# Moving margin copies, filter taps and two loads in the issue order of a two-layer window-attention kernel

## What was changed

- In the sync engine's program, strip 1's `xa` is loaded ahead of the stores of the last image pair.
- The margins of images 0 to 5 are copied at strip 26; those of images 6 and 7 after strip 32, with the wait for all copies behind them. Before, it was seven images at strip 30 and one after strip 32.
- The taps are loaded after strip 32's loads instead of ahead of strip 30's, in front of the last margin copies.
- In VectorE's program, strip 1's statistics stand behind both low parts of strip 0. The other strips keep their order.

```diff
+        EARLY = B - 2
+        FIRST = SPI * EARLY + 2
...
             load(xr, s_xr, 0, 0)
-            late.store_pair(sp, B // 2 - 1, late.tok, late.s_store)
             sp.wait_ge(s_norm[0], 1)
             load(xa, s_xa, 1, 0)
+            late.store_pair(sp, B // 2 - 1, late.tok, late.s_store)
             body(0, 0, None, 0)
             body(1, 0, 0, 0)
             sp.wait_ge(late.s_store, 16 * WIN * 2)
-            with sp.Fori(2, NS - 2) as i:
+            with sp.Fori(2, FIRST) as i:
                 body(i, 0, 0, 0)
-            sp.wait_ge(s_xo, 32 * (NS - 3))
-            repeat_margins(0, B - 1)
-            sp.wait_ge(s_dup, 48 * (B - 1))
-            for n in range(TAPS_EARLY):
-                late.load_taps(sp, n, late.tok, n * PIECE, late.s_taps)
+            sp.wait_ge(s_xo, 32 * SPI * EARLY)
+            repeat_margins(0, EARLY)
+            with sp.Fori(FIRST, NS - 2) as i:
+                body(i, 0, 0, 0)
+            sp.wait_ge(s_dup, 48 * EARLY)
             body(NS - 2, 0, 0, 1)
             body(NS - 1, 0, 0, 1)
             body(NS, 1, 0, 1)
+            for n in range(TAPS_EARLY):
+                late.load_taps(sp, n, late.tok, n * PIECE, late.s_taps)
             sp.wait_ge(s_xo, 32 * NS)
-            repeat_margins(B - 1, 1)
+            repeat_margins(EARLY, B - EARLY)
             sp.wait_ge(s_dup, 48 * B)
...
-                if more:
+                if more and la is not None:
                     xa_stats(i + 2)
                 if ln is not None:
                     front_lo(0)
...
                 if ln is not None:
                     front_lo(1)
+                if la is None and lm is None:
+                    xa_stats(1)
```

## What the kernel has to compute

```python
for i, (shift, mask) in enumerate(zip((0, 3), (None, MASK1))):
    sc = x
    x = _ln(x, ln1g, ln1b)
    if shift:
        x = jnp.roll(x, (-shift, -shift), axis=(1, 2))
    xw = _win_part(x)                      # 7 x 7 windows
    qkv = xw @ qkvw + qkvb                 # 5 heads of 32
    attn = softmax(q @ k.T * HEAD_DIM ** -0.5 + bias (+ mask))
    x = _win_rev((attn @ v) @ projw + projb)
    if shift:
        x = jnp.roll(x, (shift, shift), axis=(1, 2))
    x = sc + x
    x = x + gelu(_ln(x, ln2g, ln2b) @ w1 + b1) @ w2 + b2
x3 = x @ linw + linb
# then the synthesis filters (f_syn, the "taps" here) and a 1 x 1 convolution
```

## The kernel as it stood

| what | value |
| --- | --- |
| median of 3 runs | 3060.39 us (3059.21 to 3061.86) |
| profiled execution, its time and its span | 3065.26 us, 3063.7 us |
| TensorE (PE) busy | 2933.3 us, 96% |
| VectorE (DVE) busy | 2213.7 us, 72% |
| ScalarE (ACT) busy | 1726.3 us, 56% |
| GpSimd (POOL) busy | 815.5 us, 27% |
| DMA of the sync queue | 142.41 MB, 20.3% of 16 engines' span |
| VectorE waits for a load of `xa`, 1350 to 1500 us | once, 24.9 us |
| TensorE waits for `z1t_lo` there | once, 23.5 us |
| VectorE waits for a load of `xa`, 120 to 260 us | once, 6.1 us |
| issue of the last pair's seven stores | 151.74 to 161.2 us |
| from one strip's statistics of `x1` to the next | 39.4 us (1447.45 to 1486.86); 66.6 us for the strip with the long wait |
| high parts of strip 0 written by ScalarE; low parts begun by VectorE | from 160.95 us; 170.29 us |

### Its profile

One profiled execution on the slowest core, in us unless ns is written; L12 is line 12 of the kernel. 1 busy time (PEld: TensorE's weight loads), 2 busy tenths in 40 slices (PEclk: granted clock), 3 DMA queues, 4 the chain that ended last, 5 costly groups with the idle time before them and its releaser, 6 DMA issues. The chain is left out here.

```text
span 3063.7 us, 104449 instructions
## 1 busy us (share of the span) xinstructions
PE 2933.3 (96%) x39898; PEld 2720.2 (89%) x39898; DVE 2213.7 (72%) x6736; ACT 1726.3 (56%) x4076; POOL 815.5 (27%) x1470
## 2 busy tenths in 40 slices
PE   8869999999999999996999999999999999999799
PEld 6659999999999999996999999999999999999799
DVE  5667777777777777775777777777777777777522
ACT  6436666666666666663655555655565555555321
POOL 8122222222222222221223222322232222322111
PEclk9869999999999999998999999999999999999899
DMA  6320111111111111112111111111011111112274
GB/s 142 134 83 23 38 39 39 39 39 39 39 39 39 37 29 32 39 39 81 36 44 40 40 29 31 40 40 39 21 40 40 40 22 38 40 40 42 50 138 82
DMA packets 210430, 147.38 MB, mean 48 GB/s; under 512 B 15954, under 2 KB 205205, under 8 KB 210331
## 3 DMA queue, kind: packets, MB, share of 16 engines
q1 hardware_dynamic: 207619, 142.41, 20.3%
q10 hardware_dynamic: 1008, 3.44, 0.5%
q0 software_dynamic: 1728, 0.48, 0.2%
HBM read 95.64 MB, written 52.50 MB: 48 GB/s over the span
## 5 line engine op out<-in xcount | busy, mean ns | idle before, releaser
L1597 PE MATMUL rm<-w,ht 128*112 128x160 f32 x4480 | 677.8, 301 | 0.0
L1597 PEld LDWEIGHTS rm<-w,ht 128*112 128x112 f32 x4480 | 621.0, 177 | 11.7
L1048 POOL TENSOR_TENSOR rs<-ln_tmp,mhalf 112x4 f32<-112x4 f32 (+1 forms) x128 | 118.9, 929 | 1021.2 <-DVE ln_tmp L1231 1021.2
L1146 ACT ACTIVATE ht<-rm 128x336 f32<-128x336 f32 (+1 forms) x448 | 216.4, 491 | 125.2 <-PE rm L147 125.2
L1122 ACT ACTIVATE pt<-pt_ps 113x490 f32<-113x490 f32 x256 | 149.5, 584 | 229.8 <-PE pt_ps L1547 229.8
L1089 ACT ACTIVATE qm<-ra,qpair 128x400 f32<-128x400 f32 x256 | 138.2, 591 | 219.3 <-PE ra L147 219.3
L1002 POOL TENSOR_TENSOR z<-z,one 112x448 f32<-112x448 f32 (+2 forms) x192 | 131.7, 686 | 423.6 <-DVE z L1235 423.6
L1478 PE MATMUL ra<-ident,z 112*128 112x112 f32 (+1 forms) x1280 | 161.3, 265 | 54.3 <-DVE z1t_lo L1261 33.3
L1117 ACT ACTIVATE pr<-sm 113x490 f32<-113x490 f32 x256 | 159.5, 623 | 88.5 <-DVE sm L1291 87.8
L1332 DVE TENSOR_TENSOR ot_lo<-ra,ot_hi 128x98 fp32r<-128x98 f32 x512 | 109.3, 256 | 132.4 <-ACT ot_rest L1129 129.7
L1478 PEld LDWEIGHTS ra<-ident,z 112*128 112x128 f32 (+1 forms) x1280 | 131.9, 136 | 74.3 <-POOL z L1002 38.7
(11 more groups left out here) (276 smaller groups left out, 9230.7 us busy)
## 6 DMA issues: line engine op xcount, KB each, us to landing
xa<-xs SPq DMA_DIRECT2D x128, 245.0 KB
xr<-xs SPq DMA_DIRECT2D x128, 245.0 KB
xs<-xo SPq DMA_DIRECT2D x64, 245.0 KB
ys<-yz SPq DMA_DIRECT2D x64, 245.0 KB
c_y<-ys SPq DMA_DIRECT2D x36, 260.0 KB
xs<-a_tok SPq DMA_DIRECT2D x14, 560.0 KB, 6.2
xs<-tok_late SPq DMA_DIRECT2D x14, 560.0 KB, 6.4
a_nat<-in_x ACTq DMA_DIRECT2D x7, 480.0 KB, 6.0
```

Source lines behind the costliest of these rows:

```text
L1146: act_(ht[:, f * SN + t0 * TT:f * SN + (t0 + nt) * TT], bank_m(i, lm, use)[:, 0:nt * TT], ACT.Gelu_apprx_tanh).then_inc(m_freed(i, lm, use ...
L1597: last = mm(bank_m(i, lm, use)[0:TT, t * DIM:(t + 1) * DIM], ht[:, c:c + TT], keep.w["w2", lm][:, f * DIM:(f + 1) * DIM], start=(f == 0), ...
```

## Timing with the edit

The edit hardly moved the run time (-0.41%).

The changed kernel takes 3047.09 us (median of 5 runs, 3045.10 to 3051.06) against 3060.39 us: 13.3 us less. The ratio is 0.9959, with a 95% interval of 0.9944 to 0.9973.

The account below looks back on a forecast made before the run. The prediction took TensorE, busy 96% of the span, to bound the kernel. It summed 8 us gained in the middle and 7.5 us at the start to 15.5 us, giving 3045 us, range 3037 to 3053.

Parts of the forecast that it names:

- the start: Start of the attention stage: low parts can start near 162.6 instead of 170.3, so 7.5 us go.
- the middle: Around strips 26 to 33: 27.2 us become 17.5, plus about 1.5 for slower matmuls, so 8 us gained.
- At the start 7.5 us go: TensorE's 8.7 us standstill for strip 0's low parts, queued behind strip 1's statistics, was to shrink by 7.5 us.
- Strip 30 loses its whole gap, 27.2 us: Strip 30 lasted 66.6 us against 39.4; nothing of that 27.2 us gap was to be left there.
- A new wait of about 9 us at strip 26, from issuing 18 copies: At strip 26, 18 copies at 0.80 us hold the load back by 14.3 us: about 9 us of new wait.
- A new wait of about 8.5 us in strip 33: Second layer: 9.8 us of taps and 2.4 us of copies ahead of the load make VectorE wait about 8.5 us.
- About 1.5 us for slower matmuls behind two short gaps: Behind the two new waits, strips 26 and 33, matmuls run slower, costing about 1.5 us together.

## Afterwards

### Why the prediction was nearly right

The prediction was 3045 us and the kernel takes 3047.09 us, a gain of 13.3 us where 15.5 were forecast. The main cause of the gain is twofold. The change removes VectorE's 24.9 us of waiting for strip 32's load but brings back 18.4 us in two new waits, at strips 26 and 33; and of the 8.7 us for which TensorE stood still at the start of the attention stage only 1.0 us is left. With only the start changed the kernel took 3051.06 us (ratio 0.9970, 0.9957 to 0.9982), with only margins and taps moved 3055.84 us (0.9986, 0.9976 to 0.9995). That the forecast came within 2.2 us is in part luck: the start gave about 1 us more than forecast and the middle about 3 us less.

The lengths of the strips that changed, in us, from one profiled execution of each kernel; a strip is counted from one issue of a load of `xr` to the next:

| kernel | strips 0, 1 | 26 | 30 | 33 |
| --- | --- | --- | --- | --- |
| before | 114.65 | 39.99 | 66.09 | 44.52 |
| start alone changed | 107.04 | 40.03 | 64.53 | 44.46 |
| strip 1's load alone ahead of the stores | 109.24 | 39.99 | 64.73 | 44.56 |
| strip 1's statistics alone behind the low parts | 112.24 | 39.99 | 64.86 | 44.45 |
| margins and taps alone moved | 116.23 | 49.89 | 39.44 | 55.68 |
| changed kernel | 105.41 | 49.24 | 39.42 | 55.47 |
| changed, the 18 copies at strip 26 issued as three | 108.68 | 44.09 | 39.46 | 55.79 |
| changed, taps one strip later | 106.96 | 50.04 | 39.44 | 43.77 |

- **"At the start 7.5 us go": right, a little small.** TensorE's transposes came 7.7 us earlier, counted from the first load of the stage (12.37 us behind it in place of 20.07). Over all executions with both edits, strips 0 and 1 took 107.0 us in place of 115.4, so 8.4 us. Each edit alone gave less: the load ahead of the stores shortened strip 0 by 5.9 us, the later statistics by 2.9 us, both by 8.4 us, each against one execution of the kernel before. With the low parts freed alone, the scores waited for strip 1's normalisation instead.
- **"Strip 30 loses its whole gap, 27.2 us": right in mechanism, slightly large.** It takes 39.42 us in place of 66.09, 26.7 us less. Four executions that kept the gap had 66.1, 64.5, 64.7 and 64.9 us, so 25.6 us is the fairer size, and the execution that the forecast read was the longest.
- **"A new wait of about 9 us at strip 26, from issuing 18 copies": right in size, incomplete in cause.** The wait was 8.79 us; the issue took 14.36 us, where 14.3 were forecast. But with the same bytes issued as three DMAs in 2.50 us, 3.2 us of the wait stayed: 336 of the load's 784 packets then moved only behind the copies' large packets, which ran six at a time. So 5.6 us of the wait went with the shorter issue; the rest may hang on how these copies were merged, as no other merging was tried. The Trainium skill, "Perfetto Trace Analysis", section "What 'DMA-bound' means", counts an issuing engine whose track is solid with DMA slices as a limit apart from the DMA engines themselves; the trace agrees, with issue rows back to back from 1215.70 to 1230.06 while the 16 DMA engines were 25 to 37% busy between 1218 and 1230, in steps of 2 us.
- **"A new wait of about 8.5 us in strip 33": the step that was too small.** The wait was 9.61 us. Part of the shortfall is arithmetic: the forecast's own terms (the old issue at 1540.4, 9.8 us of taps, 2.4 us of copies, 5 us to land, VectorE ready at 1548.5) come to 9.1 us and were rounded down to 8.5. Besides, the 20 tap loads took 11.31 us to issue, not the 9.79 us of their old place; there they followed a wait for everything to land, here they follow a store and a load that are still moving. With the taps one strip later, the wait in strip 33 was gone and strips 33 and 34 took 9.3 us less together. The last copies and their landing, 8.4 us, had stood ahead of the same load and fitted in once the taps were gone: the wait came mainly from the sum of the two blocks.
- **"About 1.5 us for slower matmuls behind two short gaps": the term that was mis-sized.** The forecast took it that shorter gaps would cost less clock: it read 2.3 us on top of the long wait and put 1.5 us for the two short ones together. Counted over VectorE's waits, the two short gaps cost 1.8 us in this pair of executions (strip 26 grew by 9.25 us, strip 33 by 10.95). Averaged over three executions each they grew by 9.7 and 11.15 us, 2.45 us over the waits. Counted over TensorE's own idle time, a short gap costs as much as a long one: 2.0 to 3.0 us on top of 7.2 to 7.3 us of idle time in strip 26 and 8.3 to 8.6 us in strip 33, in six readings, against 3.2 us in the kernel before and 1.8 to 2.0 us in three other executions on top of 23.1 to 23.6 us of idle time in strip 30.

Put together from these averages: 8.4 + 25.6 - 9.7 - 11.15 = 13.15 us, close to the 13.3 us of the medians. The forecast had 7.5 + 27.2 - 19 = 15.7. Middle and start erred in opposite directions: the middle gave 4.8 us in place of 8, the start 8.4 in place of 7.5. Of what the middle lacks, 1.6 us is the long gap read from its longest execution, 0.9 us the two waits and about 1 us the slow restarts.

The clock shows in the windows of the changed kernel around the wait in strip 26. Behind the window stand its length, the busy time of PE, PEld, DVE, ACT and POOL, each with its number of instructions, the granted clock of TensorE as a share of full speed, and the share of the DMA engines and GB/s:

```profile
1228.00:1232.00 4.00, 2.23 (x17) 1.98 (x15) 0.00 (x0) 2.27 (x5) 0.00 (x0) 1.00 0.34 93
1232.00:1235.00 3.00, 0.00 (x0) 0.00 (x0) 0.00 (x0) 0.00 (x0) 0.00 (x0) 0.80 0.69 160
1235.00:1238.00 3.00, 0.48 (x3) 0.48 (x3) 2.71 (x9) 0.00 (x0) 0.90 (x6) 0.50 0.00 0
1238.00:1241.00 3.00, 3.00 (x17) 2.84 (x16) 2.86 (x10) 2.04 (x4) 2.22 (x6) 0.56 0.00 0
1241.00:1245.00 4.00, 4.00 (x27) 3.77 (x26) 1.74 (x7) 2.47 (x7) 0.94 (x1) 1.00 0.00 0
```

and of the kernel before around its long wait:

```profile
1420.00:1424.00 4.00, 0.00 (x0) 0.00 (x0) 0.00 (x0) 0.00 (x0) 0.00 (x0) 0.50 0.76 201
1424.00:1428.00 4.00, 1.35 (x7) 1.18 (x8) 3.54 (x13) 0.48 (x1) 1.62 (x9) 0.50 0.00 0
1428.00:1432.00 4.00, 4.00 (x18) 3.99 (x17) 3.81 (x12) 1.58 (x3) 1.78 (x3) 0.50 0.00 0
1432.00:1436.00 4.00, 4.00 (x45) 3.57 (x44) 0.22 (x2) 2.78 (x7) 0.66 (x1) 0.92 0.00 0
```

After either gap the granted clock is 0.50, the 1.2 GHz level, and TensorE begins its work at that level; full speed, 2.4 GHz, is back by the window from 1241 and near 0.92 in the one from 1432. The Trainium skill, "TensorE: Matmul & The Clock Gate", section "What's actually happening", says that "the default state is throttled, and activity releases the throttle". The traces agree: 0.50 while TensorE stands still, 1.00 again after it has been at work. What a gap costs beyond its own length went with the time that TensorE worked at 0.50 behind it, and that time differed between executions more than by the gap: 6.0 us in the execution of the kernel before, whose strip lost 3.2 us on top, and 3.2 to 3.6 us in three others with the same long gap, which lost 1.8 to 2.0 us; 3.1 to 5.5 us behind the short gaps. So the restart is paid once per gap whether the gap is 7 or 23 us, and splitting one gap into two pays it twice.

### What to carry to other kernels

When one engine issues all transfers in program order, count the issue time of each block of DMAs (here 0.80 us per DRAM-to-DRAM copy, 0.49 to 0.57 us per tap load) against the slack of the next load behind it. Here that slack was about 5.6 us in a strip of layer 0 (14.36 us of issuing made 8.79 us of waiting) and about 9 us in a strip of layer 1 (11.01 us made 2.02). Move such a block to where the slack is largest, one block per gap between loads, and merge its DMAs before looking at bytes; then check in the DMA packets that the merged data does not hold the load back on some of the DMA engines. A gap of TensorE that is made smaller but not removed still costs its slow restart unless it becomes very short: with 1.82 us of idle time at strip 26 (the copies issued as three) the clock still fell to 0.50 and the strip was 4.1 us longer than before the change, while with 1.01 us in strip 34 (taps one strip later) the clock stayed at 1.00 and the strip was 2.3 us longer. So a move that turns one gap into two is worth less than the waits say.

### What the runs showed of the hardware

- The 18 copies took 14.36 us to issue and three DMAs with the same rows 2.50 us, so nearly all of the issue time went by the number of DMAs (0.80 and 0.83 us each), not by rows or bytes.
- The same 20 tap loads took 9.79 us to issue with the queue drained ahead of them, and 11.31 and 11.01 us right behind a store and a load. The extra time lies in two of the twenty loads each time (1.34 and 1.39 us, 1.12 and 1.30 us), where most took 0.43 us; why these two was not tried.
- A load of `xa` was used 4.0 us after the end of its issue where copies had been issued one by one, and 10.3 us where three large copies, a store and a load were still moving. The three merged copies moved their 18 packets of 35,840 bytes six at a time, and 336 of the load's 784 packets came only behind them.
- Parts that no edit touched varied between executions: stage A from 144.8 to 150.9 us, the tail from 232.8 to 235.6 us. A difference of two spans has to be read stage by stage before it is put down to a change of this size.
